# A decoder block on one core: the recurrence moved beside the next batch's attention, the attention rebuilt, the loops unrolled

## Chip, cores and metric

One Trainium2 chip, one of its NeuronCores. The metric is the time of one execution on the device in microseconds; several runs of each kernel are compared.

## What is computed

Four batches of T = 1024 tokens of C = 1024 channels in fp32 go through three residual blocks, each behind a layer norm without weights.

```python
# attention without softmax: 32 heads of 32 channels, ReLU on q and k
vk  = einsum('bhen,bhdn->bhed', v_with_a_row_of_ones, relu(k))   # per head 33 x 32
out = einsum('bhed,bhdn->bhen', vk, relu(q))                     # numerator and denominator
out = out[:, :, :-1] / (out[:, :, -1:] + EPS);  x = x + out @ w_proj.T + b_proj
# recurrence along the tokens, for each channel; k = layernorm(x), v = ctx
y = (A*p + E*v) / (A*q + E);  (p, q, o) = decayed (p, q, o) with (k, v) added
x = x + y
# FFN on the better half of the tokens: score = layernorm(x) @ w_r, the 512 highest of 1024
x[chosen] += gelu(layernorm(x)[chosen] @ w1 + b1) @ w2 + b2      # 1024 -> 4096 -> 1024
```

All matrix products are made of three fp32r products (high times high, high times low, low times high), so each fp32 operand is first split into a rounded high part (written by ScalarE) and a low remainder (written by VectorE or GpSimd).

## The kernel before

The program has two phases, each with one instruction stream per engine, ordered by hand and tied by semaphores.

**Attention** (`attention_phase`, a loop over the four batches). 1024 tokens are normalised, transposed on TensorE and split. Eight groups of 128 key and 128 value channels follow (`group`): for each of eight token tiles `k_and_v` issues 24 matmuls of 256 columns, ScalarE writes the high parts (L354, L355), VectorE the low ones (L207, L209), and `k_times_v` adds three matmuls of 130 columns. `head_blocks` masks the result to the heads and builds a second block of the same size for the denominators. Sixteen query units (8 channel tiles by 2 token halves of 512) issue 24 matmuls of 512 columns and six for numerator and denominator; `attend` (L246) adds the epsilon, takes a reciprocal of 128x512 (L251) and multiplies, 16 times a batch. `project` (L507) then needs all channels of a token tile: 48 matmuls of 512 columns with `o` as the stationary and the split `w_p` as the moving operand. VectorE adds x and bias (L282), normalises again, TensorE transposes, and ScalarE stores keys for the recurrence. Every batch loads all weights again and splits them again (ScalarE L336, GpSimd L297).

**Recurrence and FFN** (`wkv_ffn_phase`, `weave`). The recurrence has 16 units a batch (8 channel tiles by 2 halves of 512 tokens). A unit has 11 VectorE instructions of 128x512 (three of them scans), four on GpSimd (`unit_logs`, `unit_own_v`), five activations on ScalarE with two table loads, four transposes on TensorE. Eight row tiles follow (add to x, layer norm, score), then scores go through DRAM to all partitions, are ranked, and the chosen rows are gathered. The FFN of a batch has 16 steps; a step loads and splits 256 hidden channels of w1 and w2 and issues 96 matmuls of 512 columns. `weave(-1, False, True)` runs the first batch's recurrence alone; a loop of three runs the FFN of batch b with the recurrence of batch b + 1, eight units in six steps; `weave(B - 1, True, False)` runs the last FFN alone.

```python
            weave(-1, False, True)
            with pe.Fori(0, B - 1) as b:
                weave(b, True, True)
            weave(B - 1, True, False)
```

Each engine works strictly in the order of its stream: an instruction that waits holds all behind it. SP issues nearly all DMAs in the same manner.

## Time and profile before

| | |
|---|---|
| median of 3 runs | 4246.38 us (4239.54 to 4247.32) |
| profiled execution, its own time = its span | 4244.1 us |
| instructions in the profile | 52009 |
| DMA traffic | 409.61 MB |

The profiled execution took 4244.1 us from its first to its last instruction, 2.3 us under the median of the runs; no time beside the span is recorded for it. The page's busy shares are averages over stages that have different limits, so the stages are read one by one in windows. L numbers are lines of the kernel before. PEclk is the granted share of TensorE's clock.

### The profile page before, as it was taken

What the parts mean: (1) busy time and instruction counts of PE and PEld (TensorE: products, weight loads), DVE (VectorE), ACT (ScalarE), POOL (GpSimd) and SP (SyncE); (2) the same over time, 40 slices, a digit from 0 to 9 for tenths busy, and PEclk for the clock granted to TensorE, in tenths of its full rate; (3) what the DMA queues carried; (4) which work ended last, traced back from release to release, by engine and by line L of the source; (5) the groups of instructions that cost most, each with busy time, mean ns of one, the idle gap of its engine ahead of it and who ended that gap; (6) DMA issues with size and microseconds to landing.
All of it is one profiled execution on the core that took longest, in us unless ns stands there. A gap on an engine that the chain in (4) does not pass through costs nothing.

```text
span 4244.1 us, 52009 instructions
## 1 busy us (share of the span) xinstructions
PE 3292.6 (78%) x17408; PEld 2812.7 (66%) x17408; DVE 2458.7 (58%) x3093; ACT 1254.1 (30%) x1860; POOL 1539.8 (36%) x770
## 2 busy tenths in 40 slices
PE   7998799987998799982003888858887578875998
PEld 6986699866986699862002666646666467654887
DVE  3146521754146431655774889849898498984333
ACT  2211222112211122112421555215552255521232
POOL 2111211122111211124422666437664376643443
PEclk9999899998999899986556999979899799997999
DMA  3101411033111421023142333623326333262221
GB/s 116 37 33 58 136 65 40 30 105 124 40 40 40 144 75 40 30 89 103 59 146 104 112 101 110 223 102 105 112 99 224 111 103 113 94 233 100 94 99 70
DMA packets 193600, 409.61 MB, mean 97 GB/s; under 512 B 15872, under 2 KB 81792, under 8 KB 185216
## 3 DMA queue, kind: packets, MB, share of 16 engines
q1 hardware_dynamic: 111488, 323.26, 22.1%
q10 hardware_dynamic: 76288, 67.12, 4.6%
q0 software_dynamic: 5632, 16.80, 1.0%
q8 instruction: 105, 1.72, 0.2%
q14 instruction: 87, 0.71, 0.1%
HBM read 314.81 MB, written 92.31 MB: 96 GB/s over the span
## 4 chain that ended last, share of the span: by engine, by line
PE 16%; DVE 13%; issue 12%; POOL 6%; DMA 3%; ACT 3%; DVEq 1%; ACTq 0%; SPq 0%; POOLq 0%
PE mix_h_ps L57 3%; PE mix_h_ps L58 3%; PE mix_h_ps L59 3%; PE mix_o_ps L57 2%; PE mix_o_ps L59 2%; PE mix_o_ps L58 2%; DVE mix_acc L1065 2%; DVE mix_q L1032 1%; DMA mix_k<-y 1%; DVE mix_new_v L1030 1%; POOL mix_new L792 1%; POOL mix_down_w_lo L784 1%; POOL mix_up_w_lo L780 1%; DVE mix_own L1043 1%; POOL mix_decay L793 1%
## 5 line engine op out<-in xcount | busy, mean ns | idle before, releaser
L57 PE MATMUL att_pair<-att_w_hi,att_act_hi 128*128 128x256 f32 x2048 | 594.8, 290 | 1.9 <-issue 1.6
L58 PE MATMUL att_pair<-att_w_lo,att_act_hi 128*128 128x256 f32 x2048 | 581.5, 284 | 0.0
L59 PE MATMUL att_pair<-att_w_hi,att_act_lo 128*128 128x256 f32 x2048 | 581.3, 284 | 0.0
L297 POOL TENSOR_TENSOR att_w_lo<-att_w_raw,att_w_hi 128x2048 fp32r<-128x2048 f32 x48 | 220.3, 4591 | 924.3 <-ACT att_w_hi L336 924.3
L57 PE MATMUL mix_h_ps<-mix_xT_hi,mix_up_w_hi 128*128 128x512 f32 x1024 | 432.4, 422 | 131.7 <-POOL mix_up_w_lo L780 80.1
L1065 DVE TENSOR_TENSOR mix_acc<-mix_o_ps,mix_acc 128x512 f32<-128x512 f32 x512 | 342.9, 681 | 314.8 <-PE mix_o_ps L59 314.1
L57 PE MATMUL mix_o_ps<-mix_down_w_hi,mix_h_hi 128*128 128x512 f32 x1024 | 417.7, 408 | 118.7 <-DVE mix_acc L1065 62.4
L57 PE MATMUL att_pair<-att_act_hi,att_w_hi 128*128 128x512 f32 x1024 | 405.5, 396 | 83.3 <-DVE att_w_lo L272 83.3
L780 POOL TENSOR_TENSOR mix_up_w_lo<-mix_up_raw,mix_up_w_hi 128x1024 fp32r<-128x1024 f32 x128 | 330.5, 2582 | 329.2 <-ACT mix_up_w_hi L890 329.2
L784 POOL TENSOR_TENSOR mix_down_w_lo<-mix_down_raw,mix_down_w_hi 128x1024 fp32r<-128x1024 f32 x128 | 335.5, 2621 | 261.0 <-ACT mix_down_w_hi L895 261.0
L207 DVE SCALAR_TENSOR_TENSOR attk_kv_lo<-att_pair,attk_kv_hi 128x128 fp32r<-128x128 f32 x256 | 74.5, 291 | 606.2 <-ACT attk_kv_hi L355 606.2
L58 PE MATMUL mix_h_ps<-mix_xT_lo,mix_up_w_hi 128*128 128x512 f32 x1024 | 423.2, 413 | 0.0
L59 PE MATMUL mix_h_ps<-mix_xT_hi,mix_up_w_lo 128*128 128x512 f32 x1024 | 420.1, 410 | 0.0
L58 PE MATMUL mix_o_ps<-mix_down_w_lo,mix_h_hi 128*128 128x512 f32 x1024 | 409.6, 400 | 0.0
L59 PE MATMUL mix_o_ps<-mix_down_w_hi,mix_h_lo 128*128 128x512 f32 x1024 | 409.5, 400 | 0.0
L58 PE MATMUL att_pair<-att_act_lo,att_w_hi 128*128 128x512 f32 x1024 | 402.6, 393 | 0.0
L59 PE MATMUL att_pair<-att_act_hi,att_w_lo 128*128 128x512 f32 x1024 | 401.7, 392 | 0.0
L57 PEld LDWEIGHTS att_pair<-att_w_hi,att_act_hi 128*128 128x128 f32 x2048 | 394.2, 192 | 3.3 <-issue 3.0
L58 PEld LDWEIGHTS att_pair<-att_w_lo,att_act_hi 128*128 128x128 f32 x2048 | 394.0, 192 | 0.0
L59 PEld LDWEIGHTS att_pair<-att_w_hi,att_act_lo 128*128 128x128 f32 x2048 | 393.2, 192 | 0.0
L57 PEld LDWEIGHTS mix_h_ps<-mix_xT_hi,mix_up_w_hi 128*128 128x128 f32 x1024 | 208.0, 203 | 190.4 <-issue 96.7
L57 PEld LDWEIGHTS mix_o_ps<-mix_down_w_hi,mix_h_hi 128*128 128x128 f32 x1024 | 198.5, 194 | 186.9 <-DVE mix_acc L1065 83.0
(143 smaller groups left out, 6387.2 us busy)
## 6 DMA issues: line engine op xcount, KB each, us to landing
mix_up_raw<-w SPq DMA_DIRECT2D x128, 512.0 KB, 3.3
mix_down_raw<-w SPq DMA_DIRECT2D x128, 512.0 KB, 4.0
att_w_raw<-w_kvq SPq DMA_DIRECT2D x48, 1024.0 KB, 4.9
att_x_tok<-x SPq DMA_DIRECT2D x64, 512.0 KB, 3.2
att_w_raw<-w_p SPq DMA_DIRECT2D x16, 1024.0 KB, 4.8
x<-att_x_tok SPq DMA_DIRECT2D x32, 512.0 KB, 2.8
kT<-att_kT ACTq DMA_DIRECT2D x32, 512.0 KB, 3.9
mix_k<-kT SPq DMA_DIRECT2D x64, 256.0 KB, 3.7
```

The costliest lines, as they stand in the source:

```text
L57: pe.matmul(out, w_hi, x_hi, start=start, stop=False)
L58: pe.matmul(out, w_hi, x_lo, start=False, stop=False)
L59: return pe.matmul(out, w_lo, x_hi, start=False, stop=stop)
L207: dve.scalar_tensor_tensor(kv_lo[:, t, 0:P], bank[:, 0:P], 0.0, kv_hi[:, t, 0:P].bitcast(F32), ALU.max, ALU.subtract)
L297: pool.tensor_tensor(w_lo[:, s, :], w_raw[:, s, :], w_hi[:, s, :].bitcast(F32), ALU.subtract).then_inc(w_lo_ready, 1)
L780: pool.tensor_tensor(up_w_lo[:, f, :], up_raw[:, f, :], up_w_hi[:, f, :].bitcast(F32), ALU.subtract).then_inc(up_lo[f], 1)
L784: pool.tensor_tensor(down_w_lo[:, c, :], down_raw[:, c, :], down_w_hi[:, c, :].bitcast(F32), ALU.subtract).then_inc(down_lo[c], 1)
L792: pool.tensor_tensor(new[:, s % 2, :], k[:, s % 2, :], top[:, lo + 1:lo + HALF + 1], ALU.subtract).then_inc(logs, 1)
L793: pool.tensor_tensor(decay[:, s % 2, :], top[:, lo:lo + HALF], top[:, lo + 1:lo + HALF + 1], ALU.subtract).then_inc(logs, 1)
L1030: dve.tensor_tensor(new_v[:], new[:, s % 2, :], v[:, s % 2, :], ALU.mult).then_inc(new_v_ready, 1)
L1032: dve.tensor_tensor_scan(q[:, lo + 1:lo + HALF + 1], decay[:, s % 2, :], new[:, s % 2, :], q[:, HALF:HALF + 1] if s % 2 else 0.0, ALU.mult ...
L1065: dve.tensor_tensor(acc[:, t, c * HALF:(c + 1) * HALF], o_ps[:, t, :], acc[:, t, c * HALF:(c + 1) * HALF], ALU.add).then_inc(added, 1)
```

## The change

The two phases become one program without loops in the hardware: every instruction of all batches is written out (`build`). An engine's stream is no longer nested by hand. Each kind of work is a generator that yields a place, in microseconds of a plan, ahead of each piece; `Sides` merges an engine's generators by these places when the program is built, and the engine then runs in that fixed order. The places of this plan:

- The attention of batch b fills b x 408 to (b + 1) x 408. The recurrence of batch a is placed beside the attention of batch a + 1: its units at 408 x (a + 1) + 50 + 20 x s, its row tiles from +380 to +424, its ranks up to +447. The last batch's recurrence stands beside the first FFN; the other three FFNs (356.8 each, 21.8 a step) have no recurrence beside them, only the last batch's row tiles at the start of the second.
- The second layer norm stands at +388 to +413 of a batch's own period, the transposes of the next batch's rows (`turn_x`) at +382 to +410. The first layer norm of the next batch is made 100 us earlier and goes through DRAM (`keep_xn`, `load_xn`).
- The split weights of the first batch are kept in DRAM (`keep_split`: 16 chunks of 1 MB high and 1 MB low), and later batches load both halves and split nothing. The query chunks are used twice, once for each half of the tokens, so a batch loads 20 chunks.
- Denominators are shared: one 128x32 block per channel tile accumulates all 32 heads into 32 rows of one bank over 8 units, so there are two reciprocals of 32x512 a batch instead of 16 of 128x512. They go to DRAM and come back broadcast over the channels, four DMAs for each channel tile; GpSimd multiplies for the first token half, VectorE for the second. The matmul has still 512 columns.
- The projection is made of 32 chunks of 24 matmuls with 256 columns; the first eight chunks need only the first token half (`PROJ`). x arrives and x1 leaves in 256-column pieces. Three banks take turns for the results of keys, values and projection.
- The recurrence has one buffer instead of two for `decay`, `new`, `y` and the stored tokens; Ln and Exp use one activation table, loaded once (with the last batch, beside Gelu, once a unit).

```diff
-                def attend(u):
-                    dve.wait_ge(o_done, b * 16 + u + 2)
-                    dve.wait_ge(nd_done, b * 16 + u + 1 + 2)
-                    dve.tensor_scalar(rden[:], pair[2 + u % 2][:, 1, :], ATT_EPS, None, ALU.add).then_inc(rden_step, 1)
-                    dve.wait_ge(rden_step, (b * 16 + u) * 2 + 1)
-                    dve.reciprocal(rden[:], rden[:]).then_inc(rden_step, 1)
-                    dve.wait_ge(rden_step, (b * 16 + u) * 2 + 2)
-                    dve.tensor_tensor(o[:, u // 2, u % 2 * HALF:u % 2 * HALF + HALF], pair[2 + u % 2][:, 0, :], rden[:],
-                                      ALU.mult).then_inc(o_done, 1)
...
-                    for h in range(2):
-                        if t == 0:
-                            pe.wait_ge(w_lo_ready, b * 16 + 14 + h * 2 + 2)
-                        for k in range(KT):
-                            mm = product3(pe, pair[s][:, h, :], o_view(w_hi, s)[:, k, :], o_view(w_lo, s)[:, k, :],
-                                          act_hi[:, k, h * HALF:(h + 1) * HALF], act_lo[:, k, h * HALF:(h + 1) * HALF],
-                                          k == 0, k == KT - 1)
-                    mm.then_inc(proj_done, 1)
...
+PERIOD = 408.0
+KV_STEP, Q_STEP, P_STEP, P_LAST = 3.1, 6.8, 3.0, 3.6
+UNIT = 20.0
+FFN_STEP = 21.8
+PROJ = [(c, h * 4 + t) for h in range(2) for c in range(2) for t in range(4)]
+PROJ += [(c, t) for c in (2, 3) for t in range(TT)]
+LAST = PROJ.index((3, 0))
...
+def at_unit(a, s):
+    return PERIOD * (a + 1) + 50.0 + UNIT * s
+def at_row(a, t):
+    return at_unit(a, UNITS) + 10.0 + 5.5 * t
...
+class Sides:
+    def __init__(self, *programs):
+        self.programs = [[next(p, None), p] for p in programs]
+    def upto(self, place):
+        while True:
+            due = [s for s in self.programs if s[0] is not None and s[0] <= place]
+            if not due:
+                return
+            s = min(due, key=lambda s: s[0])
+            s[0] = next(s[1], None)
...
+            def weights():
+                        if (b, i) in direct_number:
+                            chunk_used(sp, b, i - 2)
+                            split_kept(sp, *((b, i - 2) if i >= 2 else (b - 1, i + 18)))
+                            split_kept(sp, 0, piece(i) if piece(i) < 12 else piece(i) + 4)
+                            rows_ = slice(piece(i) * P, piece(i) * P + P)
+                            sp.dma_start(w_hi[:, s, :].bitcast(F32), split_hi[rows_, :]).then_inc(w_in[s], 16)
+                            sp.dma_start(w_lo[:, s, :].bitcast(F32), split_lo[rows_, :]).then_inc(w_in[s], 16)
...
+            def heads_down():
+                        sp.wait_ge(rden_step, 2 * r + 2)
+                        sp.dma_start(rden_dram[ds(r * HEADS, HEADS), :], rden[0:HEADS, :]).then_inc(rden_stored, 16)
+                        for c in range(KT):
+                            u = 16 * b + 8 * h + c
+                            yield at_norm(b, h, c) - 4.0 if c < 2 else at_norm(b, h, c - 2) + 0.1
+                            sp.wait_ge(rden_stored, 16 * r + 16)
+                            reached(sp, o_norm, u - 1)
+                            for j in range(4):
+                                row = r * HEADS + 4 * c + j
+                                sp.dma_start(rd_bc[32 * j:32 * j + 32, c % 2, :],
+                                             rden_dram[ds(row, 1), :].to_broadcast([32, HALF])).then_inc(bc_in[c % 2], 16)
...
+            def heads_down():
+                        pool.wait_ge(bc_in[c % 2], 64 * (4 * (2 * b) + c // 2 + 1))
+                        pool.wait_ge(num_out, u + 1)
+                        pool.tensor_tensor(o_raw[:, c, :], o_raw[:, c, :], rd_bc[:, c % 2, :], ALU.mult).then_inc(o_norm, 1)
+                        yield at_norm(b, 0, c) + 2.9
+                        pool.wait_ge(o_hi_ready, u + 1)
+                        pool.tensor_tensor(act_lo[:, c, 0:HALF], o_raw[:, c, :], act_hi[:, c, 0:HALF].bitcast(F32),
+                                           ALU.subtract).then_inc(o_lo_ready, 1)
...
+            act.preload_act_table_set(LN_EXP_SET)
...
+            def heads_down():
+                        dve.wait_ge(nd_done, 16 * b + 8 * h_ + 8)
+                        reached(dve, rden_stored, 16 * r)
+                        dve.tensor_scalar(rden[0:HEADS, :], den_ps[h_][0:HEADS, :], ATT_EPS, None, ALU.add).then_inc(rden_step, 1)
+                        dve.wait_ge(rden_step, 2 * r + 1)
+                        dve.reciprocal(rden[0:HEADS, :], rden[0:HEADS, :]).then_inc(rden_step, 1)
+                        if h_:
+                            for c in range(KT):
+                                n = 16 * b + 8 + c
+                                yield at_norm(b, 1, c)
+                                dve.wait_ge(bc_in[c % 2], 64 * (4 * r + c // 2 + 1))
+                                dve.wait_ge(num_out, n + 1)
+                                dve.tensor_tensor(o_raw[:, c, :], o_raw[:, c, :], rd_bc[:, c % 2, :], ALU.mult).then_inc(o_norm, 1)
+                                if c:
+                                    dve.wait_ge(o_hi_ready, n)
+                                    dve.tensor_tensor(act_lo[:, c - 1, HALF:T], o_raw[:, c - 1, :],
+                                                      act_hi[:, c - 1, HALF:T].bitcast(F32), ALU.subtract).then_inc(o_lo_ready, 1)
...
+            def project():
+                        dve.tensor_tensor(xq[:, s, :], main[i % 3][:, 0, 0:256], xq[:, s, :], ALU.add).then_inc(x1_ready, 1)
...
+            def numerators():
+                        product3(pe, num_ps[s], kvb_hi[:, c, 0:P], kvb_lo[:, c, 0:P], q_hi[:, s, :], q_lo[:, s, :], True, True)
+                        mm = product3(pe, den_ps[h_][0:HEADS, :], kvb_hi[:, c, P:P + HEADS], kvb_lo[:, c, P:P + HEADS],
+                                      q_hi[:, s, :], q_lo[:, s, :], c == 0, c == KT - 1)
+                        mm.then_inc(nd_done, 1)
...
+            def project():
+                        if t % 4 == 0:
+                            o_done(pe, b, t // 4)
+                        if i < 2:
+                            pe.wait_ge(q_lo_ready, 16 * b + 16)
+                        elif i == 2:
+                            pe.wait_ge(num_out, 16 * b + 15)
+                        else:
+                            pe.wait_ge(x1_ready, 32 * b + i - 2)
+                        for kk in range(KT):
+                            mm = product3(pe, main[i % 3][:, 0, 0:256], act_hi[:, kk, t * P:(t + 1) * P], act_lo[:, kk, t * P:(t + 1) * P],
+                                          w_view(w_hi, s)[:, kk, :], w_view(w_lo, s)[:, kk, :], kk == 0, kk == KT - 1)
+                        mm.then_inc(p_main, 1)
...
+            sides = Sides(turn_x(), keys_values(), keys_times_values(), queries(), numerators(), project(), turn_k(), turn_y(),
+                          turn_rows(), up(), down())
+            sides.rest()
```

## Rows read from the trace of the kernel before

**Rows 1.** The page: busy engines; TensorE's busy tenths in 40 slices

```profile
PE 3292.6 (78%) x17408; PEld 2812.7 (66%) x17408; DVE 2458.7 (58%) x3093; ACT 1254.1 (30%) x1860; POOL 1539.8 (36%) x770
...
PE   7998799987998799982003888858887578875998
```

**Rows 2.** Windows: stretch, length, busy us of PE, PEld, DVE, ACT, POOL, then PEclk

```profile
516.80:1001.20 484.40, 426.51 (x2723) 386.79 (x2722) 212.83 (x324) 96.67 (x193) 92.48 (x38) 0.95 0.20 70
1945.00:2291.00 346.00, 17.83 (x64) 11.44 (x64) 234.25 (x280) 101.60 (x132) 130.52 (x88) 0.50 0.31 107
2816.00:3340.50 524.50, 405.78 (x1632) 320.79 (x1633) 419.46 (x449) 221.13 (x276) 296.19 (x154) 0.89 0.38 130
3863.00:4244.00 381.00, 358.83 (x1568) 296.02 (x1568) 120.25 (x174) 103.85 (x129) 154.51 (x69) 0.96 0.26 91
```

**Rows 3.** The page's costliest groups: the output projection of the attention

```profile
L57 PE MATMUL att_pair<-att_act_hi,att_w_hi 128*128 128x512 f32 x1024 | 405.5, 396 | 83.3 <-DVE att_w_lo L272 83.3
```

**Rows 4.** Timeline of PE (start us, us): key-and-value steps, query steps

```profile
216.61 0.33 PE L57 MATMUL att_pair<-att_w_hi,att_act_hi 128*128 128x256 f32 x1
219.80 0.33 PE L57 MATMUL att_pair<-att_w_hi,att_act_hi 128*128 128x256 f32 x1
...
299.74 0.39 PE L57 MATMUL att_pair<-att_q_hi,att_kvb_hi 128*128 128x512 f32 x1
306.60 0.39 PE L57 MATMUL att_pair<-att_q_hi,att_kvb_hi 128*128 128x512 f32 x1
```

**Rows 5.** Head blocks, first batch, by tile: ns, first and last start us

```profile
L216 DVE TENSOR_TENSOR att_kvb<-att_pair,att_mask x8: 292/292/292, 66.5 to 254.6; 128x128 f32<-128x128 f32 x8
```

**Rows 6.** VectorE by line, second batch's attention (516.8 to 1001.2): busy us, mean ns

```profile
L251 DVE RECIPROCAL att_rden<-att_rden 128x512 f32<-128x512 f32 x16 | 53.6, 3353 | 0.5
L249 DVE TENSOR_SCALAR att_rden<-att_pair 128x512 f32<-128x512 f32 x16 | 11.1, 692 | 1.8 <-PE att_pair L59 0.6
L272 DVE TENSOR_TENSOR att_w_lo<-att_o,att_w_hi 128x1024 fp32r<-128x1024 f32 x8 | 11.8, 1485 | 0.0
L282 DVE TENSOR_TENSOR att_x_tok<-att_pair,att_x_tok 128x1024 f32<-128x1024 f32 x8 | 9.8, 1224 | 38.5 <-PE att_pair L59 38.5
L201 DVE TENSOR_TENSOR att_act_lo<-att_pair,att_act_hi 128x1024 fp32r<-128x1024 f32 x8 | 9.7, 1218 | 1.8 <-ACT att_act_hi L344 1.8
```

**Rows 7.** Windows: recurrence alone, woven loop, FFN alone, rows, ranks, woven rows

```profile
2000.00:2186.00 186.00, 15.61 (x56) 10.02 (x56) 148.70 (x148) 82.65 (x109) 83.64 (x50) 0.50 0.17 52
2402.20:2578.10 175.90, 147.96 (x609) 117.91 (x609) 154.09 (x149) 94.49 (x120) 117.25 (x57) 0.93 0.33 108
3900.00:4200.00 300.00, 300.00 (x1325) 248.43 (x1324) 93.28 (x139) 89.01 (x111) 132.65 (x56) 1.00 0.27 93
2193.80:2242.80 49.00, 0.00 (x0) 0.00 (x0) 39.31 (x65) 1.28 (x1) 4.40 (x8) 0.50 0.87 315
2247.80:2258.70 10.90, 0.00 (x0) 0.00 (x0) 10.52 (x17) 0.00 (x0) 0.00 (x0) 0.50 0.00 0
2680.80:2786.00 105.20, 77.42 (x294) 58.36 (x292) 88.48 (x118) 21.18 (x26) 38.85 (x23) 0.92 0.59 215
```

**Rows 8.** Timeline of VectorE: one form, without and with GpSimd at work

```profile
2197.65 0.81 DVE L1091 TENSOR_SCALAR mix_k<-mix_new,mix_s_mv,mix_s_rstd 128x1024 f32<-128x1024 f32 x1 [0.67 <-POOL mix_s_rstd L838]
...
2752.80 2.89 DVE L1091 TENSOR_SCALAR mix_v<-mix_own_v,mix_s_mv,mix_s_rstd 128x1024 f32<-128x1024 f32 x1 [0.88 <-POOL mix_s_rstd L838]
```

**Rows 9.** Timeline: scores stored by DMA, loaded back by DMA, first reader

```profile
2242.86 0.35 SPq L750 DMA_DIRECT2D score<-mix_score  x1
...
2247.85 1.28 DVE L1103 SCALAR_TENSOR_TENSOR mix_y<-mix_y_tok,mix_score,mix_tie 128x1024 f32<-128x1024 f32 x1 [5.08 <-DMA mix_y_tok<-score]
```

**Rows 10.** The page's DMA issues: KB each, us to landing

```profile
att_w_raw<-w_kvq SPq DMA_DIRECT2D x48, 1024.0 KB, 4.9
```

**Rows 11.** Timeline of PE: first transposes and last matmul of the last FFN

```profile
3863.08 1.97 PE L1255 MATMUL mix_h_ps<-mix_ident,mix_xn 128*128 128x128 f32 x8 [29.16 <-DVE mix_xn L1147]
...
4228.63 0.39 PE L59 MATMUL mix_o_ps<-mix_down_w_hi,mix_h_lo 128*128 128x512 f32 x1
```

2183 lines of the change are left out of this document (1082 added, 1101 removed).

## Prediction

> **What bounds the kernel now.** I read the page first: TensorE is busy 78% of the span, and its slices show where it is not: a hole of four slices after the first half, and digits of 6 to 8 beside it [rows 1]. Windows by stage then tell the stages apart [rows 2]. The second batch's attention takes 484.4 us, with TensorE at 426.5 and VectorE at 212.8. The recurrence of the first batch alone takes 346.0 us with TensorE at 17.8 and a granted clock of 0.50, the lower of its two levels. A woven batch (FFN beside the next recurrence) takes 524.5 us, TensorE 405.8, VectorE 419.5. The last FFN takes 381.0 with its scatter. So 4244 us are four attentions up to 1945, 346, three times 524, and 381. Three different limits: in the attention TensorE with short holes; in the recurrence a chain through VectorE, GpSimd and ScalarE; in the weave VectorE. The page's group of the projection shows one hole of the attention: 83.3 us in four batches before its first matmul, all ended by VectorE's low half of `o` [rows 3], which comes behind 16 long reciprocals.
>
> **TensorE's work after the change.** A key-and-value step (24 matmuls of 256 columns, three of 130) has a pitch of 3.19 us, a query unit of 30 matmuls one of 6.86 [rows 4]. 64 steps: 204. 16 query units: 110; the denominator's three matmuls now hold 32 stationary columns, so between 0.12 (3.19/27) and 0.229 each (6.86/30); as the moving side keeps 512 columns I take 0.229 (all at 0.12 would save 21 us in four batches). Projection: 32 chunks of 24 at 24/27 of 3.19, 2.84 us: 91, four more than 384 matmuls at 0.229. Transposes: eight took 1.97 us after 29 us of idling [rows 11]; beside dense matmuls I take half, so 16 tiles cost 16 us and the recurrence's four a unit 8 us. Sum: 204 + 110 + 91 + 16 + 8 = 429 us a batch. The first batch lacks the 8, but starts from nothing. Its head blocks lie at 66.5 to 254.6, a pitch of 26.87 a group where eight steps need 25.52 [rows 5]; without the loop's boundary the last comes at 254.6 - 7 x 1.35 = 245. Then 110, 91 and 16: 462.
>
> An FFN alone: from the first transposes at 3863.1 to the last matmul at 4228.6, 366 us, then 15 us of scatter [rows 11]; 96 matmuls a step at 300/1325 = 0.226 [rows 7] are 21.7 us, and nothing in the change makes them fewer. TensorE alone would thus end at 462 + 3 x 429 + 15 + 4 x 366 + 15 = 3243 us (the 15 between attention and FFN is the plan's 13 and a store).
>
> **VectorE, the second claimant.** Its attention work falls from 212.8: 14 of 16 reciprocals go (-46.9) and as many epsilon additions (-9.7), half of the low part of `o` goes to GpSimd (-5.9), and 32 short additions of x1 in place of eight of 1.22 cost 0 to 12 more; I take 3 [rows 6]. 153 us remain. Recurrence alone: 148.7 busy us for 14 units, 10.6 a unit; eight row tiles 39.3, ranks 10.5 [rows 7]. Beside an attention VectorE then has 153 + 170 + 50 = 373 us, 87% of 429. In the woven loop of before it was busy 154.1 of 175.9 us, 88%, while TensorE needed only 6 x 21.7 = 130 [rows 7]: so 88% is about as full as such a stream gets. The average just fits: 373/0.876 = 426.
>
> It doesn't fit where the plan piles up. Between +380 and +420 of a period stand the row tiles (39.3), the second layer norm (eight times a row's 4.9 less its addition 1.22 and product, about as long: 20), the next rows' low halves (9.7, [rows 6]) and 5 us of x1 and key-value work: 74 us of VectorE against 42 of TensorE. In an in-order stream the next batch's low key-value halves stand behind them, so TensorE waits: **+32 us** in the second to fourth batch.
>
> **The head chain.** After the last denominators: 0.69 + 3.35 (an instruction on 32 partitions costs between a small part of [rows 6] and all of it; I take all, as the 512 elements of a partition stay), then a store and a load through DRAM, 5.0 us for the scores from issue to first reader [rows 9], then eight channel tiles through two slots. Each needs four issues of about 0.35 on SP, a landing and a multiplication: at least 1.4 us by the issues, at most 5.0 by [rows 9]; I take 2.3, 18 us, then 1.6 for the last split. 29 us in all. The chain starts 4 us into the projection (first chunk, last numerator) and ends at 33; the eight chunks that need only the first half end at 24: a hole of **9 us** a batch (0 to 25). The first half's 16 GpSimd instructions lie under the second half's 55 us of queries.
>
> **Covered parts.** Later weights come as 2 MB a chunk, every 13.7 us at the fastest; 1 MB lands in 4.9 us [rows 10], so 9.8 at most; uncovered, it would be 2 us for each of eight query chunks. The layer norm's way through DRAM has 100 us. SP issues some 250 DMAs a period, 85 us of 429, but in order: a wait there holds weights behind it. A unit's own chain was 186/14 = 13.3 us with two table loads; one buffer less may add up to 3, and a place every 20 us covers that beside the attention. Unrolled streams cost 0 in issue: the projection, already straight code, shows no idle time ended by issue [rows 3].
>
> **The first FFN** has the last recurrence beside it, and denser than before: 16 units in 14.7 steps, not 12. A step costs VectorE 93.28/13.8 = 6.8, a unit in the weave (154.1 - 6 x 6.8)/8 = 14.2 [rows 7]: 20.4 us for each 20 of the plan, at 88% 23.3. 16 x 23.3 = 373 against 319: 366 + 54 = **420**. The second FFN meets the row tiles: four woven steps took 105.2 instead of 87 [rows 7], so 366 + 18 = 384.
>
> **Sum**: first attention 471 (462 + 9), three of 470 (429 + 32 + 9), 15, 420, 384, 732, 15: **3447 us**, 797 under the profiled execution, which stands 2 us under the median; I don't correct for that.
>
> **Rivals.**
> TensorE-bound: rows and layer norm find room, as when rows wait for less than I add up. For it: 87% on average. Then 471 + 3 x 438 + 15 + 4 x 366 + 15 = 3279.
> VectorE dearer: GpSimd makes VectorE's instructions longer. One form took 0.81 us with GpSimd quiet and 2.89 with it at work [rows 8]; a unit took 10.6 alone, 14.2 in the weave. At 14.2 beside the attention VectorE has 430 us, 491 at 88%, and with 32 + 9 a batch takes 532: 3447 + 3 x 62 = 3633. Against it: GpSimd was busy 67% in the loop and 45% in the recurrence alone, and here it has 16 x 83.64/14 = 96 us of units in 429, with the head and bias work beside them. By the Trainium skill (GPSIMD Engine Reference, Key points), GpSimd shares its SBUF interfaces with VectorE and contends with VectorE instructions that run in a two-port mode or have two SBUF inputs. By that rule this rival is the likelier one, since most of a unit's instructions have two SBUF inputs; [rows 8] agree in kind, the 10.6 at 45% say that the size is smaller.
> Head chain twice as long: +25 in four batches, 3547.
> Slower: the streams are in lockstep but don't overlap. If VectorE stands at a unit's waits (ScalarE's exponentials, GpSimd's differences) with the key-value halves behind them, every recurrence shows in full, as it stood alone: three attentions of 438 + 346, a first FFN of 366 + 346, and the sum is 4681. It decides from 70% exposed (967 of 1384 us over 3279). This is also the case that the change doesn't do what it says. Against it: in the woven loop of before, built in the same way, TensorE did 130 us of matmuls in 176 beside eight units that take 106 alone.
>
> **How the numbers follow.** Forecast 0.52, its own range 3330 to 3560. TensorE-bound 0.19, VectorE dearer 0.19, head chain 0.05, slower 0.04, about the same 0.01. The range from 3240 to 3690 takes in the first four with their bounds and leaves out the ends of each. About 0.2% is what a measurement of this kernel can tell from no change, and all cases but the last two are far beyond it: faster 0.95, same 0.01, slower 0.04.
>
> **What would show it.** Right: no stretch with TensorE nearly idle in the middle; attentions of about 470 us with VectorE near 80% or more; low slices at each period's end, ended by `kv_lo`, and one of about 9 us before the ninth projection chunk; a first FFN near 420. Wrong: periods over 520 with many short waits on VectorE or SP, a projection that waits for `rd_bc`, a granted clock of 0.5 for long stretches, or recurrence units pitched far over 23 us.

## The result, and the profile after

The changed kernel takes **3743.2 us** (median of four runs, 3740.3 to 3746.6), the kernel before 4243.2 beside it: a ratio of **0.882**, 95% interval 0.8805 to 0.883. It is faster by 500 us, but 296 us slower than the forecast of 3447 and 53 above the range's end of 3690. Its profiled execution spans 3741.4 us; the sums below are made against that.

The page of the changed kernel, with the lines that answer to [rows 1] and [rows 3] (L numbers are now those of the changed kernel; L112 to L114 are the three products of every matmul group):

```profile
PE 3254.6 (87%) x18944; PEld 2868.7 (77%) x18944; DVE 2046.4 (55%) x2977; ACT 1031.7 (28%) x1796; POOL 1363.4 (36%) x889
...
PE   5999889998579988589997388987699999999998
...
PEclk9999999999789998799998699999799999999999
DMA  4247662375763475853455833333633233323332
...
DMA packets 258371, 590.21 MB, mean 158 GB/s; under 512 B 26336, under 2 KB 125024, under 8 KB 235616
...
L112 PE MATMUL main<-w_hi,act_hi 128*128 128x256 f32 x3072 | 905.2, 295 | 76.8 <-DVE act_lo L980 51.5
```

The hole in the middle is gone and TensorE is busy 87%. In its place stand dips to 5 and 3, one near each period's end from the second batch on, and there the DMA row reads 7 or 8. VectorE is busy only 55%.

Windows, first the four stages of the second batch, then the FFNs (columns as in [rows 2], then DMA share and GB/s). The borders are the first matmul of the keys, of the projection and of its ninth chunk, and the last of the keys, in TensorE's timeline:

```profile
517.70:736.00 218.30, 212.53 (x1773) 211.30 (x1773) 99.14 (x231) 58.14 (x184) 37.27 (x34) 0.99 0.33 120
736.00:863.60 127.60, 114.95 (x505) 89.52 (x503) 92.98 (x120) 41.10 (x74) 58.43 (x47) 0.97 0.74 265
863.60:902.10 38.50, 25.05 (x202) 24.34 (x202) 29.32 (x39) 10.76 (x18) 15.23 (x14) 0.88 0.47 137
902.10:1048.10 146.00, 94.52 (x693) 91.83 (x693) 77.00 (x127) 20.76 (x30) 36.16 (x41) 0.80 0.72 245
...
2161.00:2603.00 442.00, 381.01 (x1628) 309.25 (x1628) 374.51 (x371) 203.26 (x257) 268.43 (x145) 0.93 0.36 115
2603.00:3013.00 410.00, 368.92 (x1572) 300.34 (x1572) 223.80 (x275) 111.31 (x137) 181.12 (x89) 0.95 0.41 138
3013.00:3376.00 363.00, 355.54 (x1568) 293.39 (x1568) 176.33 (x190) 106.89 (x132) 163.09 (x73) 0.99 0.33 105
```

Stage by stage against the forecast's terms (us; batches 1 to 4 where they differ; the best version of the experiments, e18, is for later). The last 24 chunks are counted here to the next batch's first key matmul, or to the first FFN; where the experiments say "24 chunks" alone, they end with the last chunk's own matmuls (97, 130, 133 and 133 us in the changed kernel):

| stage | forecast | changed kernel | e18 |
|---|---|---|---|
| keys and values, with the start | 245; 212 each | 253; 218, 230, 229 | 259; 220, 232, 232 |
| 16 query units | 110 each | 121, 128, 129, 125 | 111, 124, 124, 125 |
| first eight chunks and the head hole | 31.7 each (8 x 2.84 + 9) | 41, 39, 41, 40 | 43, 44, 42, 43 |
| other 24 chunks, to the next keys | 84 (24 x 2.84 + 16); 116, 116, 131 | 103; 146, 141, 179 | 92; 113, 112, 143 |
| FFN 0 to 3 | 420, 384, 366, 381 | 442, 410, 363, 365 | 438, 392, 363, 365 |

The 295 us between the span and the terms are thus, in four batches: the period's end about 120, the query stage 60, the keys 50, the head hole 35, the FFNs 30. In the worst stage, the last 146 us of the second batch, VectorE has 77.0 us of work and stands idle for 69. It is not full: something holds it. The chain of waits from 975 to 1066 us tells what (shares by line, then pieces in order of time: start, us, what):

```profile
by line: DMA kT<-kT_sb 44.4%; DMA row_y<-y 14.1%; DMA x<-xq 8.5%; DMA x_row<-x 6.2%; DVE row_x L1067 5.4%; ACT kT_sb L790 4.7%; PE k_ps L1301 3.7%; issue 3.1%; DVE s_stats L887 2.9%; PE turn_ps L1186 1.9%; ACTq L831 1.5%; DVE l_stats L887 1
...
978.58 6.43 DMA row_y<-y
...
991.15 5.62 DMA x_row<-x
...
1001.65 11.58 DMA kT<-kT_sb
...
1017.23 7.73 DMA x<-xq
```

Three quarters of this stretch is landing time of transfers: the store of the transposed keys, the row tiles' loads, the x1 store and its load back (`kT` are the transposed keys, `row_x` and `row_y` a row tile's x1 and the recurrence's y, `xq` a 256-column piece of x1; `x_row` here is the second layer norm's `x1_row`; digits are left out of names). VectorE's largest wait of this stage stands just before. Its timeline (start, us, engine, line; in brackets the idle time and what ended it):

```profile
953.22 0.42 DVE L990 TENSOR_TENSOR xq<-main,xq 128x256 f32<-128x256 f32 x1 [1.81 <-PE main L114]
...
954.07 0.42 SPq L476 DMA_DIRECT2D x<-xq  x1
...
960.28 0.60 ACT L822 ACTIVATE y_tok<-y_ps 128x512 f32<-128x512 f32 x1 [2.28 <-PE y_ps L1312]
960.91 0.37 ACTq L824 DMA_DIRECT2D y<-y_tok  x1
...
965.48 0.33 SPq L512 DMA_DIRECT2D w_r<-w_r  x1
...
966.81 0.49 SPq L523 DMA_DIRECT2D row_y<-y  x1
...
974.30 1.22 DVE L1067 TENSOR_TENSOR row_x<-row_x,row_y 128x1024 f32<-128x1024 f32 x1 [18.18 <-DMA row_y<-y]
```

VectorE reaches the first row tile when the last y has not even been copied. SP has waited for that y's store since 954.5; then it issues two constants of 0.5 MB, then the rows, which land at 974. For 18 us x1 additions and low halves stand behind, and TensorE behind these. The plan itself says so: counted from the step behind the last unit, it puts the first addition at +11 and SP's wait at +10.5, but ScalarE's copy of the last y at +13.5.

### The profile page after: what moved, and what is told of

It reads as the page before. It is cut to its first block, busy times and chain, and to the rows that moved or that the text cites. A ratio compares the mean times of both kernels' runs of the same rounds, so it can differ in the third digit from the quotient of the medians.

```text
span 3741.4 us, 48450 instructions
## 1 busy us (share of the span) xinstructions
PE 3254.6 (87%) x18944; PEld 2868.7 (77%) x18944; DVE 2046.4 (55%) x2977; ACT 1031.7 (28%) x1796; POOL 1363.4 (36%) x889
## 4 chain that ended last, share of the span: by engine, by line
PE 58%; DMA 13%; DVE 11%; issue 7%; POOL 5%; ACT 3%; SPq 3%; ACTq 0%; DVEq 0%; POOLq 0%
PE main L112 9%; PE main L113 8%; PE main L114 8%; PE h_ps L112 5%; PE h_ps L113 5%; PE h_ps L114 5%; PE o_ps L112 5%; PE o_ps L114 5%; PE o_ps L113 5%; DMA kT<-kT_sb 3%; DMA x<-xq 2%; DMA x_row<-x 2%; DMA row_y<-y 2%; SPq L459 1%; DMA rd_bc<-rden_rows 1%
## 5 line engine op out<-in xcount | busy, mean ns | idle before, releaser
L112 PE MATMUL main<-w_hi,act_hi 128*128 128x256 f32 x3072 | 905.2, 295 | 76.8 <-DVE act_lo L980 51.5
L113 PE MATMUL main<-w_lo,act_hi 128*128 128x256 f32 x3072 | 885.8, 288 | 0.0
L114 PE MATMUL main<-w_hi,act_lo 128*128 128x256 f32 x3072 | 884.7, 288 | 0.0
L112 PEld LDWEIGHTS main<-w_hi,act_hi 128*128 128x128 f32 x3072 | 608.2, 198 | 80.7 <-DVE act_lo L980 52.3
L113 PEld LDWEIGHTS main<-w_lo,act_hi 128*128 128x128 f32 x3072 | 607.6, 198 | 0.2
L114 PEld LDWEIGHTS main<-w_hi,act_lo 128*128 128x128 f32 x3072 | 605.4, 197 | 0.0
L112 PE MATMUL o_ps<-down_w_hi,h_hi 128*128 128x512 f32 x1024 | 410.0, 400 | 44.1 <-DVE acc L1161 18.3
L112 PE MATMUL h_ps<-xT_hi,up_w_hi 128*128 128x512 f32 x1024 | 404.8, 395 | 21.1 <-issue 9.3
L113 PE MATMUL o_ps<-down_w_lo,h_hi 128*128 128x512 f32 x1024 | 406.2, 397 | 0.0
L114 PE MATMUL o_ps<-down_w_hi,h_lo 128*128 128x512 f32 x1024 | 405.4, 396 | 0.0
L114 PE MATMUL h_ps<-xT_hi,up_w_lo 128*128 128x512 f32 x1024 | 402.8, 393 | 0.0
L112 PEld LDWEIGHTS o_ps<-down_w_hi,h_hi 128*128 128x128 f32 x1024 | 197.2, 193 | 92.8 <-issue 29.7
L112 PEld LDWEIGHTS h_ps<-xT_hi,up_w_hi 128*128 128x128 f32 x1024 | 195.4, 191 | 63.6 <-issue 18.5
```

The source lines that it names most:

```text
L112: pe.matmul(out, w_hi, x_hi, start=start, stop=False)
L113: pe.matmul(out, w_hi, x_lo, start=False, stop=False)
L114: return pe.matmul(out, w_lo, x_hi, start=False, stop=stop)
```

## The experiments

The theory: the excess is **transfers placed too close to their use, in front of in-order streams**. The rival, from the forecast's own words: **VectorE's load** at the pile-up (V). All edits are against the changed kernel unless said; its time is 3743.

**e1: two key buffers.** The kernel before kept two (`kT[:, s]`), the changed one keeps one.

```diff
+        kT_b = Area(att.offset).sb("kT_b", [P, KT, P])
         rd_bc = att.sb("rd_bc", [P, 2, HALF])
...
-                                reached(act, kt_stored, 16 * n)
+                                reached(act, kt_stored[t % 2], 16 * (n // 2))
```

> A second buffer for the transposed keys (in the space of rd_bc, which is idle then), each with its own semaphore; nothing else. Theory S (the stores of kT, 512-byte packets, 10 to 12 us each at the period's end, hold ScalarE's in-order stream, and with it the next batch's transposes): of the 131 us that ScalarE waits for a kT store, over 100 go, the last 24 projection chunks fall from 130-133 us to 105-115 in batches 2 to 4 and from 97 to 85-90 in the first, and the time to 3640-3690. Theory V (VectorE's load at the period's end, row tiles over the second layer norm, is what sets the pace, as forecast but larger): the 24 chunks stay within 5 us of 130, the time within 3730-3750. In between (3690-3730): the next transfer in the chain, row_y or the x1 round trip, takes over most of it.

Measured: **3714** (ratio 0.8754, 0.8739 to 0.8769). ScalarE's wait for a key store in the changed kernel (us in all, times, longest):

```profile
ACT kT_sb L790 <- DMA kT<-kT_sb: 131.4, 18, 13.3
```

It is gone from e1's list. But the stage only falls from 146 and 141 to 132 and 134: of 131 us, 29 came back. S is real and small; this is the forecast's case between the theories, in which the next transfers take over. V, by which nothing should change, is missed: the chunks come to 122, 124 and 126 us, with nearly the same work of VectorE in the second batch's stage (73.7 us for 77.0):

```profile
904.20:1035.70 131.50, 93.31 (x693) 90.36 (x693) 73.69 (x122) 20.74 (x30) 35.42 (x40) 0.86 0.79 268
```

**e2: rows earlier**, by units 17 apart in place of 20.

```diff
-    return PERIOD * (a + 1) + 50.0 + UNIT * s
+    return PERIOD * (a + 1) + 50.0 + (17.0 if a < B - 1 else UNIT) * s
```

> The recurrence units beside an attention stand 17 us apart instead of 20, so the eight row tiles end at +376 of a period, before the second layer norm begins at +388; one kT buffer as before. Both theories expect the pile to thin: the 24 chunks from 130 to about 100-110 in batches 2 to 4 and the next batch's first three steps from 23 to 10-15 us, 3620-3660. They part in what is left: theory S expects ScalarE still waiting for kT stores at the first batch's level (24 chunks at 97, some 30 us of such waits a batch less than half gone); theory V expects the 24 chunks near 84 (68 of matmuls, 16 of transposes) and the waits for kT not to matter. Third case: the denser units push VectorE past what queries and projection leave, the query stage grows by over 5 us a batch, and the time stays above 3690.

Measured: **3796**, slower (0.8939, 0.8924 to 0.8954). The waits of VectorE for the rows, before and after the edit:

```profile
DVE row_x L1067 <- DMA row_y<-y: 121.8, 26, 18.2
```

```profile
DVE row_x L1067 <- DMA row_y<-y: 205.5, 31, 19.9
```

Both theories had expected a gain. The eight row tiles now stand in the middle of the projection, ahead of the second layer norm, and cost more, though VectorE is busy 81.5 of 171 us in the second batch's stage (77.0 of 146 before). The first tile of a batch still waits 19 to 20 us, since its loads moved with it; each later one waits 3 to 8 us for a landing, where before most waited under 3. The 24 chunks take 163 to 167 us. If VectorE's load set the pace, thinning the pile would have gained.

**e3: one broadcast DMA a channel tile** in place of four; **e4: e1, e2 and e3 together.**

```diff
-                            for j in range(4):
-                                sp.dma_start(rd_bc[32 * j:32 * j + 32, c % 2, :],
-                                             rden_dram[ds(row, 1), :].to_broadcast([32, HALF])).then_inc(bc_in[c % 2], 16)
+                            sp.dma_start(rd_bc[:, c % 2, :],
+                                         rden_dram[ds(r * HEADS + 4 * c, 4), :].rearrange("(j a) n -> j a n", a=1)
+                                         .to_broadcast([4, 32, HALF])).then_inc(bc_in[c % 2], 16)
```

> The reciprocal denominators are spread by one DMA per channel tile with a four-row source in place of four DMAs; nothing else. Theory Q (the head chain is paced by SP's issues, 0.4 us each for 32 a half, between which other loads and stores stand): the hole before the ninth chunk falls from 14 us to 6-9 a batch, the query stage by 2-6 us, the time to 3690-3715. Rival: the landing (8 us beside the weights) paces it, the time stays within 3730-3750.

> The three edits together. If they act on three separate waits, the gains add up: the sum of the single gains within 25 us. If they are links of one chain (one stream of SP that all of them stand in), the sum falls short of it by over 50 us. By the sum of the middles of theories S and Q, 3540-3600.

Measured: **3780** and **3814** (0.8907, 0.8892 to 0.8922; 0.8991, 0.8975 to 0.9006). `rd_bc` holds the reciprocals broadcast over the channels. The one DMA of a tile lands 5.0 us after its issue at the fastest and 6.4 at the median; four small ones took 3.7 at the median from the first issue to the last landing, 2.2 each. The DMA share in the head chain halves, from 0.70 (884 to 896 us of the changed kernel) to 0.35 (912 to 924 of e3), so Q's saving of issues is more than paid by the landing. The Trainium skill (DMA: Bandwidth & Descriptors, Rules for kernel authors) says that an outermost dimension smaller than 16 confines a DMA to at most that many engines, here four. The halved share agrees with it, and so do the semaphores in the trace: each DMA of e3 raised its semaphore in 5 steps, one some 0.95 us after the issue and four later, as the data landed; each of the four small ones in 16. e4's sum is near the parts (-29 + 53 + 36 = +60 against +71).

**e5: row_y freed at its addition.** The product of a tile stands one tile later in VectorE's stream, so with two buffers every load waited for the tile that VectorE had just done.

```diff
-                            sp.wait_ge(s_product, 8 * a + t - 1)
+                            sp.wait_ge(row_ready, 8 * a + t - 1)
...
-                            dve.tensor_tensor_reduce(scrap[:], row_y[:, z % 2, :], w_r[:], 1.0, 0.0, ALU.mult, ALU.add,
+                            dve.tensor_tensor_reduce(scrap[:], scrap[:], w_r[:], 1.0, 0.0, ALU.mult, ALU.add,
```

> The row tiles' normalized copy goes into scrap in place of row_y, so a row_y buffer is free after its addition and its next load waits for the addition of two tiles before, no longer for the product that stands one tile later in VectorE's stream. Bytes, instructions and VectorE's busy time stay. Theory R (two row_y buffers work as one: every tile pays a whole landing of 5 to 7 us during which VectorE's in-order stream stands, a pitch of 11 us in place of 5.5, and the x1 additions and low halves behind it): of the 122 us that VectorE waits for row_y, 80 or more go; the 24 chunks fall from 130-133 us to 100-115 in batches 2 to 4, the second FFN from 410 to 390; the time 3600-3660. Theory V (VectorE's busy time at the pile-up): unchanged, 3725-3750. Theory S alone (the kT stores, then SP): the waits move to kT and x1_row, 3690-3730.

Measured: **3728** (0.8773, 0.8754 to 0.8792), 16 us, far from R's 3600 to 3660 and within what V and S allow. The second FFN falls from 410 to 396, as R says in kind; the first tile's 15 to 17 us remained, three times beside the attention and once in that FFN (97.6 of 121.8 us of waits are left).

**e6: the second layer norm later**, 6 us a tile, loads 6 us ahead; **e7: the first broadcasts right behind the store of the reciprocals; e8: e1, e5, e6, e7 together.**

```diff
-    return at_p(b, LAST + t) + 9.0
+    return at_p(b, LAST) + 16.0 + 6.0 * t
...
-                            yield at_norm(b, h, c) - 4.0 if c < 2 else at_norm(b, h, c - 2) + 0.1
+                            yield end + (7.5 if h == 0 else 4.5) if c < 2 else at_norm(b, h, c - 2) + 0.1
```

> The second layer norm and the transposed keys stand 16 us behind the chunk of the first tile and 6 us apart (9 behind each tile's chunk and 3.6 apart before), their loads 6 us ahead of use in place of 3.6; buffers and work as before. Theory L (the layer norm's way through DRAM is longer than its place in the plan allows: an x1 store lands 3 to 8 us after its issue, the load 5 us after that, so SP and VectorE stand in order with the projection's own loads and additions behind them): the first batch, which has no recurrence beside it, falls from 97 to 78-85 us in its 24 chunks, the others by 10-20 each, the next steps by 0-10 more; 3670-3710. Rival: only the waits' places move, into the next batch's first key-and-value steps, 3730-3760.

> The loads of the first two channel tiles of rd_bc stand right behind the store of the reciprocals (before: 4 us ahead of each tile's use); nothing else. Theory Q' (in the query stage the second tile's load stands on SP behind a store that waits for VectorE, GpSimd's multiplication of that tile is 8 us late, ScalarE's copies of the numerators behind it and the next query with them): the query stage of batches 2 to 4 falls from 125-129 us to 115-120, the hole before the ninth chunk by 1-2; 3700-3725. Rival: SP then waits for the reciprocals' landing with weights and rows behind it, and loses as much; 3735-3755.

> Two kT buffers and the three edits above together. If theories R, L and Q' hold, each batch's 24 chunks come to 85-95 us, the query stage to 115-120, the next steps lose under 10: attentions near 480 after the first, 3530-3600. If VectorE's load is the limit behind them, they stop at about 105-110 for the 24 chunks, and the time at 3620-3660.

Measured: **3739**, **3747** and **3676** (0.8805, 0.879 to 0.882; 0.8819, 0.8804 to 0.8833; 0.8657, 0.8643 to 0.8671). e6 does in kind what L says where no recurrence disturbs: the first batch's 24 chunks, to the next keys, fall from 103 to 90. In the others the wait moved into the next keys (229 to 245 us) and into the first FFN (442 to 454), so the rival holds for the whole. e7 gains nothing, Q' falls. The four together gain 67 where the parts add to 45. Each interval is 6 us to either side, so the surplus of 22 is likely, but not shown beyond doubt. e8's 24 chunks (119 to 122) and its time lie above what either of its forecasts says.

**e9: the first row's lead.** Units 18.5 apart beside the attentions, row tiles left at +380, SP's first loads 9.5 us ahead.

```diff
-    return PERIOD * (a + 1) + 50.0 + UNIT * s
+    return PERIOD * (a + 1) + 50.0 + (18.5 if a < B - 1 else UNIT) * s
...
-    return at_unit(a, UNITS) + 10.0 + 5.5 * t
+    return PERIOD * (a + 1) + (380.0 if a < B - 1 else 398.0) + 5.5 * t
...
-                    yield at_row(a, 0) + 0.5
+                    yield at_row(a, 0) - 9.5
```

> The row tiles beside an attention keep their places (+380 of a period, 5.5 apart) but the units stand 18.5 us apart, so the last y is stored before them, and SP's first loads of the stage stand 9.5 us ahead of the first tile in place of 0.5 behind it (beside the first FFN the row tiles move 18 us back instead). Nothing else. Theory F (the plan lets VectorE stand at the first row tile some 15 us before its rows can be there: last y, its store, SP's wait for it, two 0.5 MB constants, then the loads; the x1 additions stand behind it and TensorE behind these): the two long chunks of 22-24 and 12 us in batches 2 to 4 become one of under 8, the 24 chunks fall from 130-133 to 105-112, 3660-3690. Theory V (the sum of VectorE's work at the pile-up): no change, 3730-3750, since that work stands where it stood.

> The edit before together with the four of the earlier combined kernel (two kT buffers, the free row_y, the later second layer norm, the early head loads), which took 3676. Theory F: another 55-75 us off, 3600-3620, with the 24 chunks at 90-100 in batches 2 to 4, beside 89 of the first. Theory V: within 15 of 3676.

Measured: **3696** (0.8704, 0.8689 to 0.8718), the largest gain of a single edit, 47 us, without a byte or an instruction less; with e8's four, e10: **3637** (0.856, 0.8546 to 0.8574), 39 less than e8, between the forecasts of F and V. F's size is not met: the 24 chunks come to 117 to 126 us, not 105 to 112, and one chunk of 18 to 25 us stays, further on. By itself e9 doesn't part F from V, since the earlier units also take work of VectorE out of the stage (65.5 us in the second batch, 77.0 before):

```profile
902.80:1032.40 129.60, 90.68 (x688) 88.38 (x689) 65.47 (x113) 16.91 (x24) 28.63 (x34) 0.84 0.78 271
```

What speaks against V as the bound there is that VectorE idles for about half of this stage in every version, and the outcome of e1 and e2. Which of e9's three moves (units, row tiles, loads) gave how much was not taken apart; the first tile of a batch still waits 8 to 12 us. What ended VectorE's idle time ahead of the readers of row_y in e9 (us, times; 121.8 and 26 in the changed kernel):

```profile
  DMA row_y<-y: 56.7, 22
```

**e11: the first layer norm's leads** (loads 12 us ahead in place of 7, stores 8 behind in place of 3); **e12: all six.**

```diff
-                        yield at_ln1(b, t) - 7.0
+                        yield at_ln1(b, t) - (7.0 if b == 0 else 12.0)
```

> Of the next batch's first layer norm, which runs beside the queries, the row loads stand 12 us ahead of their use in place of 7, the stores of its result 8 us behind the statistics in place of 3. Theory N (the loads land 8 us after their issue beside the weights, VectorE stands at them, GpSimd at the variance, and the head tiles, ScalarE and the next query stand behind): the query stage of batches 2 to 4 falls from 125-129 to 115-121, that of the first from 120 to 113-117, 3700-3725. Rival: the query's holes come from the head tiles' copies and multiplications in the three streams alone; within 3735-3750.

> All six edits together. If each wait is a wait of its own, the gain of the layer norm's leads adds to the kernel before: 20-35 us less than it, about 3570-3600; if the streams only stand elsewhere instead, within 10 us of it.

Measured: **3739** and **3630** (0.8804, 0.879 to 0.8819; 0.8544, 0.853 to 0.8558). The first batch's query stage falls from 121 to 117, the others stay at 124 to 129. N holds for little, and e12 lies within 10 us of e10, as the rival of its forecast says.

**What holds the query stage** then? Its timeline in the second batch of the changed kernel:

```profile
809.21 1.41 POOL L597 TENSOR_TENSOR l_rstd<-l_var,minus_half 128x1 f32<-128x1 f32 x1 [11.12 <-DVE l_var L891]
810.60 1.29 POOL L616 TENSOR_TENSOR o_raw<-o_raw,rd_bc 128x512 f32<-128x512 f32 x1
...
822.74 0.60 ACT L770 ACTIVATE o_raw<-k_ps 128x512 f32<-128x512 f32 x1 [1.47 <-POOL act_lo L619]
...
826.08 0.58 ACT L759 ACTIVATE q_hi<-main 128x512 fp32r<-128x512 f32 x1
...
826.69 0.69 DVE L954 SCALAR_TENSOR_TENSOR q_lo<-main,q_hi 128x512 fp32r<-128x512 f32 x1 [2.51 <-ACT q_hi L759]
```

GpSimd stands 11 us at the first layer norm's variance, the first head tile behind it. ScalarE's copy of a numerator waits for a head tile's slot, and the next query's rounding comes behind the copy and five activations of the recurrence, 13 us after the one before. In batches 2 to 4 one unit so takes 15 to 17 us instead of 6.9, and the last one 10 to 13. The next kernels ask why the chain is late. e13 leaves out the loads of the low halves of the kept weights, e14 moves the second half's 32 broadcasts to ScalarE's stream:

```diff
-                            sp.dma_start(w_lo[:, s, :].bitcast(F32), split_lo[rows_, :]).then_inc(w_in[s], 16)
...
-                        for c in range(KT):
+                        for c in range(KT if h == 0 else 0):
```

> The changed kernel without the loads of the low half of the kept weights (40 loads of 1 MB less in batches 2 to 4, 4 in the first; the low halves of earlier chunks stand in their place, so the product of the low weights is left wrong). Theory W (weights and small loads share SP's queue and the 16 engines: a weight chunk of 2 MB lands 12 us after its issue, and what is issued behind it, rd_bc, x_row, k, as late): the query stage falls from 125-129 us to 117-121, the hole before the ninth chunk by 2-4, SP's and VectorE's waits for x_row and rd_bc by half; 3670-3700. Rival (the head tiles' streams hold the query by their own order): within 3730-3745.

> ScalarE issues the second half's 32 rd_bc loads of a batch in place of SP, at the same places; nothing else. Theory Q (the second half's chain is paced by SP's issues, where x1 stores, xq loads, k and v stand between): the hole before the ninth chunk (first eight chunks 38-41 us) falls to 31-35, 3710-3730. Rival: landing and VectorE's order pace it, the eight chunks stay within 2 us, 3735-3750.

Measured: e13 **3718** (0.8767, 0.8751 to 0.8783); e14 **3737** (0.8808, 0.8793 to 0.8823). Half the weight traffic is worth 25 us over the whole kernel, but the query stages of batches 2 to 4 stay (128, 128, 123; the first falls from 121 to 117), and the eight chunks stay within 2 us in both. Neither contention with the weights nor SP's issues set these two stages in batches 2 to 4.

e15 is e12 with y's transposes 4 us later, e16 adds e14's edit and later transposes of the second layer norm; e17 is e12 with y later only beside the FFN and the head tiles later, e18 is e17 with the first layer norm beside the keys:

```diff
-                        yield at_unit(a, s + 1) + 13.0
+                        yield at_unit(a, s + 1) + 17.0
...
-    return at_nd(b, 7) + 10.5 + 4.2 * c if h == 0 else at_nd(b, 15) + 10.5 + 1.5 * c
+    return at_nd(b, 7) + 16.5 + 3.6 * c if h == 0 else at_nd(b, 15) + 10.5 + 1.5 * c
...
-    return -45.0 + 5.0 * t if b == 0 else at_q(b - 1, 0, 0) + 4.0 + 12.5 * t
+    return -45.0 + 5.0 * t if b == 0 else at_kv(b - 1, 1, 0) + 10.0 + 18.0 * t
```

> The kernel with the six edits (3630), with the transposes of y and ScalarE's copies of them 4 us later in the plan. Theory Y (beside the first FFN TensorE stands in order at y's transposes, 42 to 61 us in 9 to 15 waits, because VectorE is behind its places): the first FFN falls from 453 to 425-440, the kernel to 3600-3620. Rival: VectorE's own load beside the FFN is the limit (374 busy of 442 us): 453 stays within 6.

> The six edits, ScalarE's issues of the second half's loads, the later transposes of y, and the transposes of the second layer norm 3 us later behind their normalization. If Q, Y and the wait of TensorE for the normalized rows (64 us in 18 waits) are real, 3550-3590; if only one of them, 3600-3620; if none, within 10 of 3630.

Measured: e15 **3621**, e16 **3629** (0.8534, 0.852 to 0.8548; 0.8555, 0.8539 to 0.8571). With y's transposes later the first FFN falls from 453 to 437, and TensorE's wait at them there from 39 us to 19, so Y holds for 15 us there, though the kernel's interval still overlaps e12's. Most of it undoes what e6 had cost in this FFN: the changed kernel had 442. The rest of e16 gains nothing.

> The six edits (3630), the later transposes of y beside the first FFN alone, and the first half's head tiles 6 us later in the plan, 3.6 us apart in place of 4.2 (GpSimd's multiplications and splits, ScalarE's roundings and the numerators' copies that wait for them). Theory H (the query stage stands because ScalarE's in-order stream holds the next query's rounding behind a copy that waits for the chain of denominators, store, load, GpSimd, which is some 6 us longer than its place): the query stage falls from 129-131 us to 121-125 in batches 2 and 3, the chunk before the ninth stays; with 15 us of the first FFN, 3585-3605. Rival (what holds the query is GpSimd and VectorE behind the units and the layer norm, wherever the head tiles stand): the query stage stays within 2 us, 3610-3625.

> The same, with the next batch's first layer norm beside the keys and values (18 us apart from the second group on) in place of beside the queries. If the layer norm is what holds GpSimd and VectorE in the query stage: another 3-6 us of each query stage, and of the first; 15-25 us less than the kernel before. If it only moves its waits into the key-and-value stage, which then grows by as much: within 8 us of it.

Measured: e17 **3622** (0.8531, 0.8514 to 0.8548), e18 **3615** (0.8516, 0.8502 to 0.8531). The head tiles' place gives 2 to 4 us in two query stages and takes 2 to 3 in the others: H falls. Without the layer norm beside the queries the first batch's query stage is **110.5**, the forecast's 110, and the second and third fall from 127 and 128 to 124; the keys grow by 1 to 7 (in the first batch by 7, as much as its queries gain). So the layer norm is a real share of the query stage, but over the whole kernel e18 and e17 are 7 us apart with overlapping intervals. The recurrence's units remain as what the other batches have and the first has not.

e18 is the best version: 129 us under the changed kernel and 0.852 of the one before (e15 and e17 overlap with its interval). Its last stage of the second batch, and its first FFN:

```profile
892.00:1005.40 113.40, 88.52 (x665) 86.94 (x665) 56.72 (x97) 13.35 (x18) 25.78 (x31) 0.87 0.79 281
...
2056.00:2493.00 437.00, 389.04 (x1660) 314.16 (x1660) 397.31 (x387) 209.95 (x266) 277.98 (x148) 0.94 0.39 124
```

## Why the prediction was right, and where it was wrong

**Right: the direction and the large terms.** The recurrence alone [rows 2] is gone, 346 us, and the streams overlap; the slower rival, 4681, needed 70% exposed. TensorE's own pitches held where nothing stood in the way: a key step 3.2, a query unit 6.9, a chunk 2.9. The FFN alone took 363 and 365 for 366 and 381. The scatter behind the last one is there as forecast (14.6 us behind the last matmul at 3726.8); the FFN itself is 16 shorter, since its first transposes now lie in the FFN before it.

**Wrong, the step that failed: "Covered parts".** That step priced the ways through DRAM at nothing: "The layer norm's way through DRAM has 100 us" looked at the first layer norm alone, where it was true to a few us. The second layer norm's way (x1 stored, loaded, keys stored), the row tiles' loads and the y store were not costed at all, and the change leaves them almost no lead: x1_row 3.6 us, rows 4, the first row less than none, the key store one buffer in place of two. Those in the chain above land in 5.6 to 11.6. SP's order was named as a danger, but only for the weights; these were not free either (e13: 25 us for half of them). Six edits that move or unlock such transfers, and cost no work, give 114 of the 295 us back (e12; e9 also moves the units). Three more places (y's transposes, the head tiles, the first layer norm) bring it to 129 (e18). The period's end alone falls from 569 us in four batches to 459. That this lies near the forecast's 447 is luck in part, since 96 of the 447 stood for VectorE's work.

**Wrong cause: +32 for the clash.** The term took VectorE as full. The stage came out 62 and 57 us over its 84 in the second and third batch, not 32, and VectorE was idle for half of it. Its 77 us of work there look like the forecast's 74 by chance: 21 of them belong to the recurrence's units, and part of the row tiles falls into the next keys. With the leads mended the stage takes 113 against 116, again by chance: VectorE is then busy 56.7 of them, so what remains is waits too, and 88.5 us of TensorE for the 84.

**Too small: the head chain.** Forecast 4 to 33 us into the projection, a hole of 9; it ends at 38.5 (863.6 to 902.1), a hole of 13.5:

```profile
868.11 0.68 DVE L964 TENSOR_SCALAR rden<-turn_ps 32x512 f32<-32x512 f32 x1 [0.97 <-PE turn_ps L114]
868.82 3.34 DVE L966 RECIPROCAL rden<-rden 32x512 f32<-32x512 f32 x1
...
879.28 0.69 DVE L973 TENSOR_TENSOR o_raw<-o_raw,rd_bc 128x512 f32<-128x512 f32 x1
...
898.22 0.66 DVE L973 TENSOR_TENSOR o_raw<-o_raw,rd_bc 128x512 f32<-128x512 f32 x1
...
902.10 0.58 PE L112 MATMUL main<-w_hi,act_hi 128*128 128x256 f32 x1 [13.46 <-DVE act_lo L980]
```

The reciprocal costs all of its 3.34 on 32 partitions, as taken. The store and load took 7.1 for 5.0 (872.2 to 879.3); eight tiles took 18.9 to the last start, for 18; the last split and what stood before it 3.9 for 1.6.

**Wrong: "The first half's 16 GpSimd instructions lie under the second half's 55 us of queries."** They do in busy time. But ScalarE's copies wait for them in the stream that rounds the queries, and the query stage came out some 60 us over the forecast in four batches. How much of that is the head tiles' is not shown: their later place alone gained nothing (e17). They share three streams with the first layer norm (e18) and the units.

**Left out: the clock after a hole.** The terms stand at full pitch. In the last stage of the second batch the granted clock was 0.80, that is the lower of its two levels for 40% of it, and TensorE was busy 94.5 us where the chunks and transposes need 84. In the head hole, 12 us without a matmul (890 to 902), it was 0.61 and in the 6 us behind it 0.64, and the first chunk there took 4.8 us for 2.9. A hole costs more than its length.

**The rivals.** TensorE-bound fell. "VectorE dearer" came nearest in time (3633), by luck: its batch of 532 us is there (530, 541), but a unit took VectorE **9.5** us beside the attention (152 us for 16, the sum of its ten lines), not 14.2, nor even the 10.6 of [rows 7]; VectorE was busy 299 of 531. (In the kernel before, too, a unit has ten instructions of 128x512, not eleven; the eleventh copies one column in 0.14 us.) Beside the first FFN, with GpSimd busy 268 of 442 us, it took 13.4 (215 for 16). One form there, then beside the second batch's attention:

```profile
L1034 DVE SCALAR_TENSOR_TENSOR work<-work,guess 128x512 f32<-128x512 f32 x15 | 29.9, 1995 | 0.5
...
L1034 DVE SCALAR_TENSOR_TENSOR work<-work,guess 128x512 f32<-128x512 f32 x16 | 13.8, 863 | 0.6
```

So the rule of the Trainium skill that the prediction weighed (GPSIMD Engine Reference, Key points) agrees in kind. The price rises with how much GpSimd works beside it. In order of GpSimd's busy share a unit took VectorE 9.5 us at 28% (147 of 531), 10.6 at 45% [rows 7], 13.4 at 61% (the first FFN) and, by the prediction's estimate from [rows 7], 14.2 at 67%. The first FFN came at 442 for 420: units pitched 24.9 us (2201.9 to 2575.5 for 15) for 23.3. TensorE stood 41.7 us at y's transposes there; e15, which halves that wait against e12, brings the pitch to 24.0.

**Open.** With every lead mended the query stages of batches 2 to 4 still take 14 us more than the first, the eight chunks with the head hole 10 to 13 more than forecast, the keys of batches 2 to 4 8 to 20. The units stand beside all of them, and VectorE, GpSimd and ScalarE serve the units between. In e18's query stages 7 to 9 of the 14 us stand in one place, the last query unit (16.2, 16.1 and 14.5 us). In the second batch:

```profile
832.68 0.63 ACT L784 ACTIVATE act_hi<-o_raw 128x512 fp32r<-128x512 f32 x1 [4.07 <-POOL o_raw L621]
...
841.96 1.11 PE L1317 MATMUL y_ps<-ident,own_v 128*128 128x128 f32 x4 [4.87 <-DVE own_v L1042]
...
844.21 0.60 ACT L764 ACTIVATE q_hi<-main 128x512 fp32r<-128x512 f32 x1 [0.50 <-ACT y_tok L827]
```

ScalarE stands 4 us at a head tile that GpSimd multiplies behind a unit's differences, with the unit's exponentials behind it; VectorE ends that unit late, TensorE stands 4.9 us at its transposes, and ScalarE copies their y before it rounds the last query. No kernel moved these pieces alone, so what an edit there would give is not shown, nor what holds the rest.

## What to carry to other kernels

In a plan of places, give each transfer its landing time as it is in the busiest stage, not in a quiet one, and ask for every wait who stands behind it in that stream: VectorE was busy 55% of the time here, and its waits still held TensorE. Count buffers by the order of the stream, not by their number: two buffers of which one is freed a tile later work as one (e5). When an edit gains little, try it together with the next wait in the chain before dropping it: four edits of 29, 16, 4 and -4 us gave 67, a surplus that is likely, though close to the intervals.

## What the runs showed of the hardware

The store of the transposed keys, 0.5 MB in 512-byte packets, landed in 5.0 us at the median of its 32 and in 8.6 to 11.6 at the period's end (four stores of the chain, issued from 1001.7 to 1060.5 us), where 276 GB/s moved beside it (980 to 1048). The rate alone doesn't explain that: two more stores there landed in 5.1 and 3.3, and the first batch's eight in 3.2 to 4.6 beside 242 GB/s (486 to 541). One DMA of 256 KB with four rows outermost landed later (6.4 us at the median) than a set of four of 64 KB (3.7, e3). Eight row tiles cost the kernel 53 us more ahead of the second layer norm than over it, with 84 us more of VectorE waiting for their landings (e2). A reciprocal took as long on 32 partitions (3.34 us) as on 128 (3.35, [rows 6]), with 512 elements in each.
